# SSD stage: two PSUM banks for the projections, C*B in the bank of the turns, fp16 parts for the sums up to a token

### What is the reference?

```python
def _mamba3(x, in_proj, conv_w, conv_b, A_log, dt_bias, D, norm_w, out_proj):
    zxbcdt = x @ in_proj
    z, xbc, dt = jnp.split(zxbcdt, [D_INNER, D_INNER + CONV_DIM], axis=-1)
    xp = jnp.pad(xbc, ((0, 0), (K - 1, 0), (0, 0)))
    conv = sum((xp[:, i:i + l, :] * conv_w[:, i] for i in range(K))) + conv_b
    xbc = jax.nn.silu(conv)
    xh, Bm, Cm = jnp.split(xbc, [D_INNER, D_INNER + D_STATE], axis=-1)
    dt = jax.nn.softplus(dt + dt_bias)
    A = -jnp.exp(A_log)
    y = _ssd(xh, dt, A, Bm, Cm) + xh * D[None, None, :, None]
    yg = y.reshape(b, l, D_INNER) * jax.nn.silu(z)
    yn = yg * jax.lax.rsqrt(jnp.mean(yg * yg, -1, keepdims=True) + EPS) * norm_w
    return yn @ out_proj
# _ssd, per chunk: dA = dt * A; Acs = cumsum(dA)
#   y = (C B^T * exp(segment sums of dA)) (dt x)  +  exp(Acs) C state
#   state = exp(sum dA) state + B^T (exp(rest of dA) dt x)
```

### Which lines change?

There are two pre_ps banks, which the fills use in turn; a fill waits for the reader of the fill before last. C*B goes to a fourth quarter of turn_ps, in the same group as the turns, and VectorE reads it when the turns are done. VectorE's order at the start of a tile becomes: state update of the last tile, state reset, skip term, first tap of X1's convolution. The sums up to a token are made of two fp16 parts (HIGH and LOW) of dt*A, accumulated in PSUM against an fp16 triangle; GpSimd spreads both parts.

```diff
-    DT, DA, LEFT, DCH = range(4)
+    DT, DA, HIGH, LOW, LEFT, DCH = range(6)
...
+                    nc.vector.tensor_scalar(high[:], da[:], DEEP, None, ALU.max).then_inc(dt_step, 1)
...
+                    nc.vector.tensor_copy(scalars[:, :, HIGH, :], high[:]).then_inc(dt_step, 1)
+                    nc.vector.scalar_tensor_tensor(out=scalars[:, :, LOW, :], in0=da[:], scalar=DEEP, in1=high[:],
+                                                   op0=ALU.max, op1=ALU.subtract).then_inc(dt_step, 1)
...
-        da_wide = [part.sb(f"da_wide{k}", [CH, SUBS, HEADS, NS]) for k in range(2)]
+        da_wide = [part.sb(f"da_wide{k}", [CH, 2, SUBS, HEADS, NS], F16) for k in range(2)]
...
-        pre_ps = part.ps("pre_ps", [CH, TILE])
+        pre_ps = [part.ps(f"pre_ps{k}", [CH, TILE]) for k in range(2)]
...
-        turn_ps = part.ps("turn_ps", [CH, 3, CH])
-        cb_ps = part.ps("cb_ps", [CH, CH])
+        turn_ps = part.ps("turn_ps", [CH, 4, CH])
...
+        def bank_free(t, what):
+
+            if isinstance(t, int):
+                if fill(t, what) < 2:
+                    return pre_drained, 0
+                t, what = FILLS[fill(t, what) - 2]
+                if what.startswith("OUT"):
+                    return added, adds(t) + 1
+                return pre_drained, drains(t, what) + 1
+            if what == "Z1":
+                return added, adds(t - 1) + 1
+            if what == "Z0":
+                return pre_drained, drains(t - 1, "BC") + 1
+            return pre_drained, drains(t, ORDER[ORDER.index(what) - 2]) + 1
...
-                    pe.wait_ge(pre_drained, LEAD + fill(t, what))
+                    drained, count = bank_free(t, what)
+                    pe.wait_ge(drained, LEAD + count)
...
-                        pair = da_wide[k][:, sub(u), 2 * p:2 * p + 2, :].rearrange("s h n -> s (h n)")
-                        last = nc.tensor.matmul(fade_ps[:, p, :], pair, upto[:], start=True, stop=True)
+                        for part16 in range(2):
+                            pair = da_wide[k][:, part16, sub(u), 2 * p:2 * p + 2, :].rearrange("s h n -> s (h n)")
+                            last = nc.tensor.matmul(fade_ps[:, p, :], pair, upto_half[:], start=(part16 == 0),
+                                                    stop=(part16 == 1))
...
-                    nc.tensor.matmul(cb_ps[:], b_t[k][:, cols], c_t[k][0:NS, cols], start=True, stop=True).then_inc(cb_raw, 1)
                     pe.wait_ge(xdt_done, LEAD + c)
                     pe.wait_ge(b_tok_done, LEAD + c)
+                    nc.tensor.matmul(turn_ps[:, 3, :], b_t[k][:, cols], c_t[k][0:NS, cols], start=True, stop=True)
...
-                    dve.wait_ge(cb_raw, LEAD + c + 1)
+                    dve.wait_ge(turned, LEAD + c + 1)
                     dve.wait_ge(mix_done, LEAD + c - 1)
-                    nc.vector.tensor_tensor(cb[u % 2][:], cb_ps[:], upto[:], ALU.mult).then_inc(cb_done, 1)
-                    dve.wait_ge(turned, LEAD + c + 1)
+                    nc.vector.tensor_tensor(cb[u % 2][:], turn_ps[:, 3, :], upto[:], ALU.mult).then_inc(cb_done, 1)
...
-                    if after_this:
-                        convolve(t + 1, 1, (1,))
                     if before:
                         chunk_out(t - 1, 1 - k, SUBS - 1)
-                        skip(t, t - 1, 1 - k)
-
                     dve.wait_ge(state_done, LEAD + SUBS * HEADS * t)
                     nc.vector.tensor_scalar(state[:], state[:], keep[:, bass.ds(t, 1)], None, ALU.mult
                                             ).then_inc(state_kept, 1)
+                    if before:
+                        skip(t, t - 1, 1 - k)
+                    if after_this:
+                        convolve(t + 1, 1, (1,))
...
-                        nc.gpsimd.tensor_copy(da_wide[k][:], now[k][:, :, DA, :].unsqueeze(3).to_broadcast(
-                            [CH, SUBS, HEADS, NS])).then_inc(da_wide_done, 1)
+                        for part16, field in enumerate((HIGH, LOW)):
+                            nc.gpsimd.tensor_copy(da_wide[k][:, part16], now[k][:, :, field, :].unsqueeze(3).to_broadcast(
+                                [CH, SUBS, HEADS, NS])).then_inc(da_wide_done, 1)
```

More of the change, by code:

```diff
@@ L1959, in build_ssd @@
     ALMOST_ONE = 1.0 - 2.0 ** -23
-    DT, DA, LEFT, DCH = range(4)
+    DT, DA, HIGH, LOW, LEFT, DCH = range(6)
+    FIELDS = 6
+    DEEP = -60000.0
     edge = TILE if back else 0
@@ L1990, in build_ssd @@
         upto = part.sb("upto", [CH, CH])
-        scalars = part.sb("scalars", [CH, NT * SUBS, 4, HEADS])
+        upto_half = part.sb("upto_half", [CH, CH], F16)
+        scalars = part.sb("scalars", [CH, NT * SUBS, FIELDS, HEADS])
         keep = part.sb("keep", [CH, NT])
@@ L2014, in build_ssd @@
             da = pre.sb("da", [CH, NT * SUBS, HEADS])
+            high = pre.sb("high", [CH, NT * SUBS, HEADS], F16)
             almost_one = pre.sb("almost_one", [CH, 1])
@@ L2133, in _ @@
                     dve.wait_ge(da_done, 1)
+                    nc.vector.tensor_scalar(high[:], da[:], DEEP, None, ALU.max).then_inc(dt_step, 1)
+                    dve.wait_ge(made, 10)
                     nc.vector.tensor_copy(scalars[:, :, DA, :], da[:]).then_inc(dt_step, 1)
+                    nc.vector.tensor_copy(upto_half[:], upto[:]).then_inc(dt_step, 1)
+                    dve.wait_ge(dt_step, 7)
+                    nc.vector.tensor_copy(scalars[:, :, HIGH, :], high[:]).then_inc(dt_step, 1)
+                    nc.vector.scalar_tensor_tensor(out=scalars[:, :, LOW, :], in0=da[:], scalar=DEEP, in1=high[:],
+                                                   op0=ALU.max, op1=ALU.subtract).then_inc(dt_step, 1)
                     dve.wait_ge(sums_exp, 2)
-                    dve.wait_ge(dt_step, 7)
+                    dve.wait_ge(dt_step, 11)
         xh = [part.sb(f"xh{k}", [CH, TILE]) for k in range(2)]
@@ L2145, in build_ssd @@
         gate = [part.sb(f"gate{k}", [CH, HALVES, TILE]) for k in range(2)]
-        now = [part.sb(f"now{k}", [CH, SUBS, 4, HEADS]) for k in range(2)]
+        now = [part.sb(f"now{k}", [CH, SUBS, FIELDS, HEADS]) for k in range(2)]
         da_upto = [part.sb(f"da_upto{u}", [CH, HEADS, CH]) for u in range(SUBS)]
@@ L2168, in build_ssd @@
         (pre_filled, pre_drained, tail_done, xbc_done, tap0_done, conv_step, conv_done, silu_done, now_done,
-         da_upto_done, seg_done, mix_exp, mix_done, cb_raw, cb_done, turned, xdt_done, xdd_done, b_tok_done,
+         da_upto_done, seg_done, mix_exp, mix_done, added, cb_done, turned, xdt_done, xdd_done, b_tok_done,
          fade_done, c_exp, c_fade_done, y_done, state_new, state_done, skipped, gated, squared, square_added, log_done, rstd_done,
@@ L2172, in build_ssd @@
             "pre_filled pre_drained tail_done xbc_done tap0_done conv_step conv_done silu_done now_done "
-            "da_upto_done seg_done mix_exp mix_done cb_raw cb_done turned xdt_done xdd_done b_tok_done "
+            "da_upto_done seg_done mix_exp mix_done added cb_done turned xdt_done xdd_done b_tok_done "
             "fade_done c_exp c_fade_done y_done state_new state_done skipped gated squared square_added log_done rstd_done "
@@ L2179, in build_ssd @@
         prime(nc, (*sems, da_wide_done))
-        START = {(-2, "X0"): 0, (-2, "X1"): 1, (-2, "BC"): 2, (-1, "Z0"): 3, (-1, "Z1"): 4, (-1, "X0"): 5, (-1, "X1"): 6,
-                 (-1, "BC"): 7, (0, "Z0"): 8, (0, "Z1"): 9, (0, "X0"): 10, (0, "X1"): 11, (0, "BC"): 12}
         ORDER = ("Z0", "Z1", "MS", "X0", "X1", "BC", "OUT")
         N = len(ORDER)
-        def fill(t, what):
[L2191 to L2198, removed]
+        FILLS = [(-2, "X0"), (-2, "X1"), (-2, "BC"), (-1, "Z0"), (-1, "Z1"), (-1, "X0"), (-1, "X1"), (-1, "BC"),
+                 (0, "Z0"), (0, "Z1"), (0, "X0"), (0, "X1"), (0, "BC")]
@@ new lines, in build_ssd, with drains @@
+        FILLS += [(t, what) for t in range(1, NT - 2) for what in ORDER]
+        FILLS += [(NT - 2, what) for what in ("Z0", "Z1", "MS", "OUT")]
+        FILLS += [(NT - 1, what) for what in ("MS", "OUT", "MS_LAST", "OUT_LAST")]
+        FIRST = FILLS.index((1, "Z0"))
+        def fill(t, what):
+            if isinstance(t, int):
+                return FILLS.index((t, what))
+            return FIRST + (t - 1) * N + ORDER.index(what)
+        def drains(t, what):
+            if isinstance(t, int):
+                return sum(1 for _, w in FILLS[:FILLS.index((t, what))] if not w.startswith("OUT"))
+            return FIRST + (t - 1) * (N - 1) + ORDER.index(what)
@@ new lines, in adds, with bank @@
+        def adds(t):
+            return t - 1
+        def bank(t, k, what):
+            if isinstance(t, int):
+                return pre_ps[fill(t, what) % 2]
+            return pre_ps[(FIRST + (k - 1) * N + ORDER.index(what)) % 2]
+        def bank_free(t, what):
+            if isinstance(t, int):
+                if fill(t, what) < 2:
[9 more added lines that the diff above has]
```

(83 more changed lines are left out.)

### What does the profiler show before the change?

The page is one execution under the profiler, slowest core; times in us unless marked ns, Lnnn a source line. Parts: engine busy times, 40 slices in busy tenths (PEclk is TensorE's granted clock), DMA queues, the critical chain, the costliest instruction groups (busy, mean ns, idle before and its releaser), DMA issues. The chain is left out here.

```text
span 9388.6 us, 115465 instructions
## 1 busy us (share of the span) xinstructions
PE 7886.2 (84%) x26503; PEld 3659.6 (39%) x26503; DVE 7111.8 (76%) x9882; ACT 4767.3 (51%) x8521; POOL 5047.2 (54%) x3150
## 2 busy tenths in 40 slices
PE   4888888888888888886887999998878888888878
PEld 1333333333333333332333444443544444544435
DVE  3999999999999999995665888886127776577741
ACT  3555555555555555554005555555326555455551
POOL 0888888888888888882671000000006666366620
PEclk7999999999999999998998999999879999799989
DMA  2333333333333333332001000000420000100005
GB/s 84 90 94 90 92 94 93 93 93 94 91 91 92 94 93 94 93 90 60 0 0 54 1 10 10 1 1 3 144 76 11 9 9 7 46 9 9 9 3 179
DMA packets 288119, 541.07 MB, mean 58 GB/s; under 512 B 40234, under 2 KB 41846, under 8 KB 283158
## 3 DMA queue, kind: packets, MB, share of 16 engines
q1 hardware_dynamic: 287766, 537.41, 18.7%
HBM read 490.83 MB, written 46.47 MB: 57 GB/s over the span
## 5 line engine op out<-in xcount | busy, mean ns | idle before, releaser
L1071 POOL TENSOR_TENSOR m_seen<-m_state,m_c_wide 128x1024 f32<-128x1024 f32 x1024 | 2408.9, 2358 | 633.7 <-DVE m_state L984 574.3
L752 PE MATMUL m_y_ps<-m_seen,k_ident 128*128 128x512 f32 x4096 | 2126.5, 644 | 2.5 <-POOL m_seen L1071 2.5
L860 ACT ACTIVATE m_fade_ps<-m_dt,m_decay 128x512 f32<-128x512 f32 x2051 | 1396.1, 687 | 1207.2 <-DVE m_state L984 1206.4
L984 DVE TENSOR_TENSOR_SCAN m_state<-m_fade_ps,m_carried,m_driven 128x512 f32<-128x512 f32 x1536 | 1887.1, 1266 | 95.1 <-ACT m_fade_ps L860 95.1
L752 PEld LDWEIGHTS m_y_ps<-m_seen,k_ident 128*128 128x128 f32 x4096 | 816.9, 204 | 875.2 <-issue 771.3
L1530 ACT ACTIVATE at_weight<-at_score_ps,at_below 128x512 f32<-128x512 f32 x1024 | 704.0, 688 | 640.7 <-PE at_score_ps L1468 519.7
L959 DVE TENSOR_TENSOR m_driven<-m_dtu,m_b_ps 128x1024 f32<-128x1024 f32 x768 | 918.9, 1203 | 60.7 <-POOL m_dtu L1046 60.7
L741 PE MATMUL m_b_ps<-m_bc,m_pick 128*128 128x512 bf16 x770 | 310.5, 410 | 548.2 <-DVE m_driven L959 548.2
L1555 DVE TENSOR_TENSOR at_w_low<-at_weight,at_w_high 128x512 f16<-128x512 f32 x1024 | 731.8, 715 | 35.2
L984 DVE TENSOR_TENSOR_SCAN m_state<-m_fade_ps,m_carried,m_pooled 128x512 f32<-128x512 f32 x512 | 633.1, 1267 | 48.4 <-ACT m_fade_ps L860 45.7
L1063 POOL TENSOR_TENSOR m_pooled<-m_dtu,m_b_copy 128x1024 f32<-128x1024 f32 x256 | 603.0, 2355 | 26.5 <-DMA m_b_copy<-rows_dram 21.8
(11 more groups left out here) (509 smaller groups left out, 15012.0 us busy)
## 6 DMA issues: line engine op xcount, KB each, us to landing
m_c_wide<-rows_dram SPq DMA_DIRECT2D x1027, 256.0 KB, 3.3
m_b_copy<-rows_dram SPq DMA_DIRECT2D x257, 256.0 KB, 4.0
f2x_ring<-in_L_ffn_weight SPq DMA_DIRECT2D x32, 1024.0 KB, 5.9
f3x_ring<-in_L_ffn_weight SPq DMA_DIRECT2D x32, 1024.0 KB, 5.5
normed_dram<-ln_normed SPq DMA_DIRECT2D x97, 256.0 KB, 2.0
m_normed<-normed_dram SPq DMA_DIRECT2D x66, 256.0 KB, 3.5
k_x<-in_x SPq DMA_DIRECT2D x8, 1024.0 KB, 12.5
m_again<-normed_dram SPq DMA_DIRECT2D x32, 256.0 KB, 3.4
```

The costliest lines, as they stand in the source:

```text
L752: nc.tensor.matmul(y_ps[h][:], const.ident[:], seen[:, n % AHEAD, h, :], start=False, stop=(n == NS - 1)).then_inc(y_done, 1)
L860: nc.scalar.activation(fade_ps[k % BANKS][:], dt[v][:, h, :], ACT.Exp, scale=decay[:, h, n:n + 1]).then_inc(fade_done, 1)
L984: nc.vector.tensor_tensor_scan(state[:, n % AHEAD, h, :], fade_ps[(2 * n + h) % BANKS][:], source, carried[v][:, h, n:n + 1], ALU.mult, AL ...
L1071: nc.gpsimd.tensor_tensor(seen[:, n % AHEAD, :, :], state[:, n % AHEAD, :, :], c_wide[:, n % AHEAD, :].unsqueeze(1).to_broadcast([CH, HALV ...
```

### What were the times without the change?

| what | value |
|---|---|
| median time | 9388.57 us |
| profiled execution, its own time | 9390.45 us |
| span of its trace | 9388.6 us |
| PE busy in the span | 7886.2 us (84%) |
| DVE busy | 7111.8 us (76%) |
| ACT busy | 4767.3 us (51%) |
| POOL busy | 5047.2 us (54%) |
| fp16 matmul 128x512 (attention, L1489), mean of one | 380 ns |
| fp32 matmul 128x512 (L2239, forward pass), mean of one pass | 646 ns |
| fp32 sums up to a token, 128x128 (L2263), mean of one pass | 310 ns |

### What was expected?

Neither VectorE nor TensorE was full; they wait in turn, TensorE pacing from a tile's last chunk to the next's first. Gains of 0.7, 0.5, 0.6 and 0.3 less 0.6 us a tile gave 9295 us, range 9240 to 9350.

### What happened to the run time?

New time over old: 1.0019, so close to no change.

The kernel takes 9405.56 us with the change (median of 19 runs, 9395.13 to 9417.34) against 9388.50 us before (19 runs, 9385.49 to 9393.64). The ratio is 1.0019, 95% interval 1.0012 to 1.0026: a small loss, clear of the noise, where 93 us of gain were forecast.

The account below looks back on a forecast made before the run.

Parts of the forecast that it names:

- 93 us of gain: Whole kernel: 1.5 us a tile, 96 us over 64 tiles, less some 3 us of new preparation.
- The step that failed: TensorE's 1.1 us wait ahead of Z1: removing it starts ScalarE's silus and the first tap about 0.5 us earlier.
- The base: Forward-pass tile of 512 tokens: 29.38 us, VectorE busy 22.25 us and TensorE 25.75 us, waiting for each other in turn.
- the 1.5 us that were summed up: Gain a tile: 0.7 + 0.5 + 0.6 + 0.3 - 0.6 us.
- The fp16 parts: Sums up to a token: half of 0.61 us, 0.3 us, gained in each of two TensorE-stretch chunks, 0.6 us a tile.
- The rival that was named: VectorE holds everything, banks only move idle time; late turns and longer copies cost 0.6 us a tile: 9427 us; slower 0.06.
- C*B coming after the turns of x and B: VectorE's wait for C*B: about 0.3 us lost at each of two waits, 0.6 us a tile.
- GpSimd's longer copies: GpSimd copies 1 us more a tile, into 9.5 us of idle time; in the slower case they add to the cost.

### Why was the prediction wrong?

**The main cause.** The stage walks 64 tiles of 512 tokens, in four chunks each; in the first part of a tile VectorE sets the pace, and from the last chunk on TensorE does. The change makes a tile at full clock shorter, 27.7 us against 28.4. But it lets TensorE run ahead of VectorE, with one idle gap of 2.66 us ahead of the last chunk's sums between tokens, for which TensorE waits until VectorE has made mix. In 33 of 54 tiles the granted clock falls right behind that gap, from 1.0 to 0.50 (2.4 to 1.2 GHz), just where TensorE begins to set the pace. Of these, 25 take 30.8 to 30.9 us, and 8, in which it stays low for about half as long, take 29.2 to 29.3. The mean of 54 tiles rose from 28.80 to 29.38 us. This is shown twice: filling about 3.8 us of idle TensorE time a tile with unused matmuls kept the clock at 1.0 and gave 27.7 us in every tile, 9315.9 us for the kernel; putting back a single wait of TensorE (the projection Z1 waits until ScalarE has read the projection Z0), which cut the gap to 1.5 us, gave tiles of 27.7 us too and 9314.8 us, against 9405.6 us with the change as it is.

The Trainium skill describes the pattern on its page "TensorE: Matmul & The Clock Gate", section "A second HAM failure mode: psum-queue depth-cycling": in a bf16 kernel, short idle times of TensorE between groups of matmuls, as PSUM banks take turns, let its clock swing between the two levels. The traces here agree on the swing, for fp32 matmuls, with windows of 3 us at 1.00 and at 0.50 in the same tile; but the kernel before swings too, with its one projection bank (23 of 54 tiles at a mean clock of 0.94).

**The step that failed.** With one bank, TensorE waited 1.1 us ahead of Z1 until ScalarE had read Z0. The prediction said that this wait lies in the stretch in which VectorE is full, and that removing it only lets ScalarE start its silus, and the first tap of the convolution, 0.5 us earlier. The first half is right. But time taken from a wait in a stretch that another engine sets does not vanish: it moved to the next wait of the same engine and joined it. The gap ahead of the last chunk's sums between tokens was 0.9 us in a tile at full clock before, 2.7 us with the change, and 1.5 us with the wait ahead of Z1 put back. Part of the rest comes from the shorter fp16 sums: put alone on the kernel before, they gave a gap of 1.5 us, and with the change but fp32 sums it was 2.3. The prediction did not ask where TensorE's freed time would go, nor what the clock would do behind it; it put both at nothing. And the 0.5 us did not come: with the wait ahead of Z1 put back the tile took 27.69 us, as without it. Where ScalarE got ahead, it waited for VectorE's convolution instead (20.0 us in 800 us after, 8.2 before).

**The base was a slowed tile.** The prediction took a tile of 29.38 us as its measure. The mean clock of 0.94 stood in that tile's row and was passed over: 31 of 54 tiles before took 28.4 us, all at 1.00, and 23 took 29.3 to 29.4, all at 0.94. In all 23 the clock fell early in the tile, in the stretch in which VectorE is full, and there it did cost 1.0 us. The rows are 3 us of such a tile, and the whole of it: length, busy time of TensorE, of its weight loads, of VectorE, ScalarE and GpSimd, and the granted clock (0.50 and 0.94):

```profile
7455.53:7458.53 3.00, 3.00 (x14) 2.08 (x14) 2.93 (x5) 1.01 (x2) 3.00 (x4) 0.50 0.00 0
...
7452.53:7481.88 29.35, 25.71 (x118) 14.68 (x116) 22.25 (x47) 16.90 (x27) 19.87 (x19) 0.94 0.03 9
```

The gap of 0.93 us that TensorE has at full clock is gone in these tiles, so TensorE reaches its own stretch late. With the change its gaps are longer, and the same kind of fall, early in the tile, is made up there: 27.7 us at 0.94 as at 1.00. At full clock the change is worth 0.7 us a tile of the 1.5 us that were summed up, and against the mean of before 28.80 - 27.70 = 1.1 us. Over 64 tiles 1.1 us makes 70 us; with the clock mended, 9387.8 - 9315.9 = 72 us were measured. So most of the 93 us that were forecast is there, and the clock takes it back. But some 0.4 us a tile of it comes from tiles before that the clock had slowed (28.80 against 28.4 at full clock), a gain that the sum did not contain.

**The fp16 parts were oversized.** The sums up to a token, made of two fp16 parts, were put at a gain of 0.6 us a tile, half of the time of the fp32 passes in two chunks. Four passes did shrink from 0.61 to 0.39 us. But with the sums in fp32 and the rest of the change kept, a tile at full clock took 27.9 us against 27.7, a gain of 0.2 us; with the fp16 parts alone on the kernel before it took 28.3 to 28.4 us against 28.4, and the kernel 9392.3 against 9387.8 us, no difference. With one bank, TensorE's waits for ScalarE's copies grew from 19.4 to 21.9 us in 800 us as the sums got shorter, so part of the saved time was waited away there; and 37 of 54 tiles were slowed by the clock in place of 23.

**The rival that was named was half right.** The prediction did name, as the way to be slower, that the banks might only move idle time; but it put the cost on C*B coming after the turns of x and B, and on GpSimd's longer copies, and not on the clock. With the sums in fp32 and so one copy in place of two the kernel took 9414.1 us and not less; with C*B late and both copies kept, but the clock held by the unused matmuls, it took 9315.9 us. How much of the 0.7 us the second bank, the order of the state reset and the place of C*B each give or cost was not separated.

**What stays open.** With the change all 33 slow tiles have the gap of about 2.66 us, but it is not followed by a low clock in every tile: 7 of the 21 short ones have it and a clock of 1.00 throughout, as the tile from 7448.00 us, which takes 27.69 us. In the other 14 the clock had fallen earlier, behind gaps of 1.11 and 0.75 us, which nearly every tile has; TensorE then came later and waited only about 1.0 to 1.1 us. Which tile is hit was not settled. The lengths come in a pattern: two to six tiles of 30.8 to 30.9 us, one of 29.2 to 29.3, three of 27.7, and so on. Behind a gap of 2.3 us, with the sums in fp32, the clock still fell in 33 tiles; behind one of 1.5 us, with Z1's wait put back, it did not. Why, the runs do not show.

### What carries over to other kernels?

Removing a wait of an engine that is ahead anyway need not shorten the work; here it moved the idle time to that engine's next wait, and one long gap of TensorE just ahead of its own critical stretch cost more than the wait did. So look where the freed time will land, and where the next stretch depends on TensorE's clock, try leaving its idle time in pieces, or filling it; both did away with the loss here. Idle time ahead of that stretch is also slack: a fall of the clock that came early was made up in it. When a row is taken as the measure of a tile, read its granted clock first, and compare tiles at the same clock.

### What did the hardware show?

- The same two fp32 passes of the mean square took 1.02 us at full clock and 1.77 us when the clock fell behind the gap of 2.66 us. In other tiles it fell behind gaps of 1.11 and 0.75 us close together (the sums between tokens then took 2.07 us in place of 1.12). Neither gap brought a fall in every tile.
- A fall of the clock cost 3.16 us a tile (30.85 - 27.69) where TensorE set the pace. In VectorE's stretch it cost nothing with the change (27.69 and 27.69), and 1.0 us in the kernel before (29.35 and 28.39), where TensorE had a gap of 0.93 us to make it up.
- A wait added on TensorE made the kernel 91 us faster, as much as about 3.8 us of useless matmuls a tile did.
